# Three look-ups of the first pair from whole fp32 tables, their splits moved behind the first Gram products

## The diff under test

In pair 0 the tables 0, 1 and 2 (`RAW = 3`; 10, 8 and 8 blocks) are multiplied in full fp32, one product per block from `table_raw`, and need no split. They are rounded and split later: VectorE's splits stand between its one-hots of pair 1 behind the second copies of Gram blocks, ScalarE's roundings between its copies of the look-ups of pair 1, which takes the tables in the order 3 to 8, 0 to 2, 9. Tables are loaded in the order 0, 3, 1, 4, 2, 5, 6, 7, 8. One one-hot of pair 1 instead of two stands ahead of the first Gram blocks; the third look-up of pair 1 sums in a bank of the transposes. The 16 products at the start that fill the wait become 8. The loop over the pairs is unrolled, the one-hots become numbered chunks (a table that does not fit its buffer is made in two halves, in pairs 2 and 3), ids are loaded for two look-ups at a time, and the look-up slots of odd pairs stand 5 columns further in `features`.

```diff
+RAW = 3
+SPLIT_ORDER = tuple(range(RAW, K1H)) + tuple(range(RAW)) + (K1H,)
+LATER_TABLES = SPLIT_ORDER
+LATE_ROUNDS = (1, 2, 3, 6)
+LOAD_ORDER = (0, 3, 1, 4, 2, 5, 6, 7, 8)
-WARM_UP = 16
+WARM_UP = 8
+LOOKUPS = (
+    [(k, (0,)) for k in range(K1H)],
+    [(k, (1,)) for k in LATER_TABLES],
+) + tuple([(k, (s,)) for k in range(K1H + (s in EXTRA_PAIRS))] for s in range(2, PAIRS))
...
# VectorE
             def split_table(k):
+                if k < RAW:
+                    dve.wait_ge(chunk_multiplied, k + 1)
...
-                    begin, end = (EARLY, 2 * EARLY) if first else (0, ONEHOT_SLOTS)
+                begin, end = (1, 1 + ONEHOT_SLOTS) if first else (0, ONEHOT_SLOTS)
...
-                    for k in range(end, lookups(s + 1)):
-                        make_onehot(s + 1, k, False)
-                        if first and k == 5:
-                            split_table(K1H)
+                for n, c in enumerate(coming[end:]):
+                    make_onehot(c)
+                    if first and n < RAW:
+                        split_table(n)
+                    if first and c == chunks_of_pair(1)[-2]:
+                        split_table(K1H)
...
-            for k in range(K1H):
-                if k >= ONEHOT_SLOTS:
-                    make_onehot(0, k, True)
-                split_table(k)
-            for k in range(EARLY):
-                make_onehot(1, k, False)
-            over_pairs(dve, step)
+                make_onehot(k)
+            for k in range(RAW, K1H):
+                split_table(k)
+                make_onehot(k)
+            make_onehot(chunks_of_pair(1)[0])
+            for s in range(PAIRS):
+                step(s)
...
# ScalarE
+            def fill_features(s):
+                for i in range(lookups(s)):
+                    copy_lookup(s, i)
+                    if i == 0:
+                        place_dense(s)
+                    if s == 1 and i in LATE_ROUNDS:
+                        round_table(SPLIT_ORDER[K1H - RAW + LATE_ROUNDS.index(i)])
+                    copy_transposes(s, 0, groups_after(s, i))
...
# TensorE
+            def look_up(s, i):
+                k, pairs = LOOKUPS[s][i]
+                sums = lookup_sums(s, i)
+                whole = s == 0 and k < RAW
+                if whole:
+                    pe.wait_ge(table_loaded[k], 16)
+                elif s == 0 or s == 1:
+                    pe.wait_ge(table_split, parts_split(k))
...
+                        if whole:
+                            last_mm = pe.matmul(sums, table_raw[k][0:KROWS, kt, :], onehot_block(c, kt).bitcast(f32),
+                                                start=kt == 0, stop=kt + 1 == KTS[k])
+                            continue
```

More of the change, by code:

```diff
@@ L51 @@
 ONEHOT_SLOTS = 3
-ID_PARTS = ((0, 1), (1, 3), (3, 6), (6, 10))
+SLOT_BLOCKS = KTS[0:ONEHOT_SLOTS]
+EVEN_FIRST, ODD_FIRST = (4, 5, 6, 7, 8), (0, 1, 2, 3)
+SHIFT = 5
+EXTRA_AT = len(ODD_FIRST)
+DENSE_AT = EXTRA_AT + 1
+GATHERED_AT = DENSE_AT + 1
+EVEN_FIRST_AT = GATHERED_AT + NGATHER - 1
+TABLE_AT = {k: n for n, k in enumerate(ODD_FIRST)} | {k: EVEN_FIRST_AT + n for n, k in enumerate(EVEN_FIRST)} | {
+    K1H: EXTRA_AT}
+RAW = 3
[3 more added lines that the diff above has]
+LOAD_ORDER = (0, 3, 1, 4, 2, 5, 6, 7, 8)
 EARLY = 2
-WARM_UP = 16
+WARM_UP = 8
 NEIGHBOURS = FEATURES - 1
@@ L82, in is_extra, with plan_chunks, chunks_of, chunks_of_pair @@
 def is_extra(s):
-    return s in EXTRA_PAIRS if isinstance(s, int) else False
+    return s in EXTRA_PAIRS
 def extras_before(s):
-    return sum(p < s for p in EXTRA_PAIRS) if isinstance(s, int) else len(EXTRA_PAIRS)
+    return sum(p < s for p in EXTRA_PAIRS)
+LOOKUPS = (
+    [(k, (0,)) for k in range(K1H)],
+    [(k, (1,)) for k in LATER_TABLES],
+) + tuple([(k, (s,)) for k in range(K1H + (s in EXTRA_PAIRS))] for s in range(2, PAIRS))
 def lookups(s):
-    return K1H + is_extra(s)
+    return len(LOOKUPS[s])
 def lookups_before(s):
-    return K1H * s + extras_before(s)
+    return sum(lookups(p) for p in range(s))
+def plan_chunks():
+    chunks = []
+    for s, made in enumerate(LOOKUPS):
+        for i, (k, pairs) in enumerate(made):
+            begin = 0
+            while begin < KTS[k]:
+                room = [SLOT_BLOCKS[(len(chunks) + n) % ONEHOT_SLOTS] // len(pairs) for n in range(ONEHOT_SLOTS)]
+                left = KTS[k] - begin
+                count = next(n for n in range(1, 2 * ONEHOT_SLOTS) if sum((room * 2)[:n]) >= left)
+                size = min(room[0], -(-left // count))
+                chunks.append((s, i, begin, begin + size))
+                begin += size
+    return chunks
+CHUNKS = plan_chunks()
+def chunks_of(s, i):
+    return [c for c, chunk in enumerate(CHUNKS) if chunk[0:2] == (s, i)]
+def chunks_of_pair(s):
+    return [c for c, chunk in enumerate(CHUNKS) if chunk[0] == s]
+def plan_ids():
+    loads = [(0, 0, 1)]
+    for s, made in enumerate(LOOKUPS):
+        i = 1 if s == 0 else 0
+        while i < len(made):
+            both = i + 1 < len(made) and len(made[i][1]) + len(made[i + 1][1]) == 2
+            loads.append((s, i, i + 1 + both))
+            i += 1 + both
+    return loads
+ID_LOADS = plan_ids()
+ID_PLACES = 5
+ID_COLS = 2 * PAIR
+def load_width(n):
+    s, begin, end = ID_LOADS[n]
+    return sum(PAIR * len(LOOKUPS[s][i][1]) for i in range(begin, end))
+def ids_at(s, i):
+    n = next(n for n, (of, begin, end) in enumerate(ID_LOADS) if of == s and begin <= i < end)
+    begin = ID_COLS * (n % ID_PLACES) + PAIR * (i - ID_LOADS[n][1])
+    return n, begin, begin + PAIR * len(LOOKUPS[s][i][1])
+def groups_after(s, i):
+    late = groups(s) - lookups(s)
+    return range(max(i + late, 0) if i else 0, max(i + late + 1, 0))
+def first_slot(s):
+    return SHIFT * (s % 2)
 def groups(s):
@@ L133, in build @@
         table_hi = [sbuf(f"table_hi{k}", [128, KTS[k], D], f32r) for k in range(NTABLES)]
-        onehot = [sbuf(f"onehot{i}", [128, KTS[i], PAIR], f32r) for i in range(ONEHOT_SLOTS)]
-        ids = sbuf("ids", [128, NTABLES * PAIR], i16)
+        onehot = [sbuf(f"onehot{i}", [128, SLOT_BLOCKS[i] * PAIR], f32r) for i in range(ONEHOT_SLOTS)]
+        ids = sbuf("ids", [128, ID_PLACES * ID_COLS], i16)
         row_idx = sbuf("row_idx", [128, sum(KT_OF)], i32)
@@ L172, in build @@
         STAGED_KT = 512 // D
-        part_at = [(k, begin) for k in range(NTABLES) for begin in range(0, KTS[k], STAGED_KT)]
+        part_at = [(k, begin) for k in SPLIT_ORDER for begin in range(0, KTS[k], STAGED_KT)]
         def parts_of(k):
@@ L179, in parts_split @@
             return parts_of(k)[-1][0] + 1
-        first_banks = [0, 1, 4, 2, 3] * 2
-        bank_of = first_banks + [(0, 1, 4)[i % 3] for i in range(parts_split(K1H - 1) - len(first_banks))] + [0, 1]
-        STAGED = len(bank_of)
+        LATE = parts_split(K1H - 1)
+        bank_of = [0, 1, 4, 2, 3] + [(0, 1, 4)[n % 3] for n in range(LATE - 5)] + [
+            n % 2 for n in range(len(part_at) - LATE)]
         def staged_before(n):
@@ L193, in staged_hi, with lookup_sums, in_gram_bank, onehot_block @@
             return t_bank[bank_of[n] - 2][0:KROWS, 0:kt, :]
-        def lookup_bank(k):
-            return x_bank[k % 2] if k < K1H else g_bank[0]
+        def lookup_sums(s, i):
+            if (s, i) == (1, EARLY):
+                return t_bank[TBANKS - 1][:, 0:PAIR // TILE, :].rearrange("d f p -> d (f p)")
+            bank = g_bank[0] if in_gram_bank(s, i) else x_bank[i % 2]
+            return bank[:, 0:PAIR * len(LOOKUPS[s][i][1])]
+        def in_gram_bank(s, i):
+            return i == lookups(s) - 1 and lookups(s) % 2 == 0
+        def onehot_block(c, kt):
+            s, i, begin, end = CHUNKS[c]
+            width = PAIR * len(LOOKUPS[s][i][1])
+            return onehot[c % ONEHOT_SLOTS][0:KROWS, width * (kt - begin):width * (kt - begin + 1)]
         def transpose_banks(s, u):
-            return TBANKS - 1 if isinstance(s, int) and s == 0 and u == 0 else TBANKS
+            return TBANKS - 1 if s == 0 and u == 0 else TBANKS
         def numbers(kt):
@@ L206, in build @@
         gathered = [[sem(f"gathered{u}_{g}") for g in range(NGRP)] for u in range(2)]
-        ids_loaded = [sem(f"ids_loaded{i}") for i in range(len(ID_PARTS))]
+        ids_loaded = [sem(f"ids_loaded{i}") for i in range(ID_PLACES)]
         row_idx_made = sem("row_idx_made")
@@ L244, in build @@
         block = ctx.enter_context(nc.Block())
[L246 to L252, removed]
         def bank_blocks(u, i, j):
@@ L271, in _, with load_ids, load_ids_of @@
         def _(sp):
[L272 to L283, removed]
+            def load_ids(n):
+                if n >= ID_PLACES:
+                    s, _, end = ID_LOADS[n - ID_PLACES]
+                    sp.wait_ge(onehot_made, chunks_of(s, end - 1)[-1] + 1)
+                begin = sum(load_width(m) for m in range(n))
+                place, width = ID_COLS * (n % ID_PLACES), load_width(n)
```

(175 more changed lines are left out.)

43 lines of the change are left out of this document (18 added, 25 removed).

## The program it belongs to

```python
e = jnp.stack([tbl_0[ids[:, 0]], tbl_1[ids[:, 1]], ..., tbl_25[ids[:, 25]]], axis=1)
combined = jnp.concatenate([r_dense_output[:, None, :], e], axis=1)
interactions = jnp.einsum('bfd,bgd->bfg', combined, combined)     # Gram matrix, 27 x 27
iu, ju = jnp.triu_indices(27, k=1)
z = jnp.concatenate([r_dense_output, interactions[:, iu, ju]], axis=1)
h = jnp.concatenate([z, r_dense_output], axis=1)
h = jnp.maximum(h @ W_top1 + b_top1, 0.0)      # 607 -> 512
h = jnp.maximum(h @ W_top2 + b_top2, 0.0)      # 512 -> 256
y = h @ W_top3                                 # 256 -> 1
```

## Baseline

| | before |
|---|---|
| time, median of three | 366.76 us |
| profiled execution, its own time | 366.87 us |
| its span | 365.1 us |
| TensorE (PE) busy | 347.9 us (95%) |
| VectorE (DVE) busy | 247.2 us (68%) |
| ScalarE (ACT) busy | 185.7 us (51%) |
| GpSimd (POOL) busy | 256.5 us (70%) |
| granted TensorE clock | full in all of the span |

### Profiler output for the unedited kernel

The page is one execution under the profiler, slowest core; times in us unless marked ns, Lnnn a source line. Parts: engine busy times, 40 slices in busy tenths (PEclk is TensorE's granted clock), DMA queues, the critical chain, the costliest instruction groups (busy, mean ns, idle before and its releaser), DMA issues.

```text
span 365.1 us, 9935 instructions
## 1 busy us (share of the span) xinstructions
PE 347.9 (95%) x4090; PEld 323.7 (89%) x4090; DVE 247.2 (68%) x245; ACT 185.7 (51%) x383; POOL 256.5 (70%) x278
## 2 busy tenths in 40 slices
PE   6977788999999999999999999999999999999997
PEld 5876788998899988998899988998899988998886
DVE  6999978939589294956669294956669294963130
ACT  2898547355534545444644545444643545444553
POOL 5777777777777777777777777777777777777020
PEclk9999999999999999999999999999999999999999
DMA  6992733342142312432233411432133311312110
GB/s 189 371 337 77 252 102 91 89 124 59 52 121 59 126 52 61 123 101 75 59 92 85 128 53 50 125 94 83 50 92 87 122 56 52 108 53 59 41 25 2
DMA packets 21222, 36.28 MB, mean 99 GB/s; under 512 B 6712, under 2 KB 13322, under 8 KB 21194
## 3 DMA queue, kind: packets, MB, share of 16 engines
q0 software_dynamic: 8704, 17.62, 16.9%
q1 hardware_dynamic: 12490, 18.26, 15.9%
HBM read 32.71 MB, written 0.01 MB: 90 GB/s over the span
## 4 chain that ended last, share of the span: by engine, by line
PE 83%; DVE 9%; DMA 3%; issue 2%; ACT 1%; SPq 1%; DVEq 0%
PE x_bank L640 35%; PE g_bank L682 15%; PE x_bank L713 11%; PE t_bank L656 8%; PE x_bank L728 7%; DVE onehot L433 6%; PE x_bank L701 4%; DMA table_raw<-tbl 3%; DVE table_lo L421 3%; PE g_bank L640 1%; PE t_bank L728 1%; PE x_bank L734 1%; DVE blocks L447 1%; PE g_bank L713 1%; SPq L274 0%
## 5 line engine op out<-in xcount | busy, mean ns | idle before, releaser
L393 POOL DMA_INDIRECT rows<-tbl,index x268 | 253.7, 947 | 83.0 <-issue 78.9
L433 DVE TENSOR_TENSOR onehot<-ids,row_number 128x2048 fp32r<-128x2048 int16 (+1 forms) x74 | 178.7, 2469 | 18.8 <-PE x_bank L640 16.9
L640 PE MATMUL x_bank<-onehot,table_hi 128*128 128x256 f32 x624 | 154.9, 289 | 8.3 <-issue 4.4
L640 PE MATMUL x_bank<-onehot,table_lo 128*128 128x256 f32 x624 | 151.3, 283 | 0.0
L640 PEld LDWEIGHTS x_bank<-onehot,table_hi 128*128 128x128 f32 x624 | 119.4, 191 | 13.0 <-issue 12.1
L640 PEld LDWEIGHTS x_bank<-onehot,table_lo 128*128 128x128 f32 x624 | 119.7, 192 | 0.0
L565 ACT ACTIVATE features<-x_bank 128x256 f32<-128x256 f32 x72 | 45.7, 635 | 84.9 <-PE x_bank L640 84.0
L447 DVE COPY blocks<-g_bank 26x208 f32<-26x208 f32 x128 | 46.6, 364 | 56.2 <-PE g_bank L682 52.0
L682 PEld LDWEIGHTS g_bank<-features 128*58 128x58 f32 x2048 | 57.6, 133 | 9.3 <-issue 4.3
L682 PE MATMUL g_bank<-features 128*58 128x52 f32 x2048 | 61.3, 217 | 2.6 <-ACT features L517 1.5
L529 ACT ACTIVATE blocks<-g_bank 26x208 f32<-26x208 f32 x128 | 43.2, 338 | 24.1 <-PE g_bank L682 22.1
(11 more groups left out here) (45 smaller groups left out, 125.5 us busy)
## 6 DMA issues: line engine op xcount, KB each, us to landing
rows<-tbl,index POOLq DMA_INDIRECT x268, 2.5
table_raw<-tbl SPq DMA_DIRECT2D x6, 512.0 KB, 12.6
table_raw<-tbl SPq DMA_DIRECT2D x4, 640.0 KB, 12.7
ids<-ids_onehot SPq DMA_DIRECT2D x8, 256.0 KB, 3.8
ids<-ids_onehot SPq DMA_DIRECT2D x8, 192.0 KB, 3.4
ids<-ids_onehot SPq DMA_DIRECT2D x8, 128.0 KB, 3.3
dense_feature<-dense_t SPq DMA_DIRECT2D x8, 128.0 KB
dense<-dense_t SPq DMA_DIRECT2D x8, 128.0 KB, 2.5
```

The costliest lines, as they stand in the source:

```text
L393: pool.indirect_dma_start(out=rows[u][:, n, :], out_offset=None, in_=tables[GATHER_FIELDS[n]], in_offset=bass.IndirectOffsetOnAxis(ap=inde ...
L433: dve.tensor_tensor(onehot[k % ONEHOT_SLOTS][0:KROWS, :, :], ids[0:KROWS, PAIR * k:PAIR * (k + 1)].unsqueeze(1).broadcast_to([KROWS, KTS[k ...
L640: last_mm = pe.matmul(lookup_bank(k)[:, 0:PAIR], table[0:KROWS, kt, :], onehot[k % ONEHOT_SLOTS][0:KROWS, kt, :], start=kt + part == 0, st ...
```

## Forecast, written ahead of the run

VectorE was taken to bound the kernel to about 68 us, then TensorE. The first Gram product's 4 us gain, less 4.2 us of deferred splits and 1.5 us waiting, left the last look-up 0.4 us earlier: 366.2 us, range 363.6 to 368.6.

## Timing with the edit

The edit cost 1.3% of the run time.

The changed kernel takes 371.43 us (median of four runs, 371.37 to 371.60) against 366.71 us before on the same chip: ratio 1.0129, 95% interval 1.0111 to 1.0146, so 4.7 us slower. The profiled execution has a span of 369.8 us (365.1 before).

The account below looks back on a forecast made before the run.

Parts of the forecast that it names:

- VectorE bounds the kernel up to about 68 us, TensorE behind it, so only the moment of the first layer-1 product of pair 0 can move: Whole kernel: only TensorE's reaching that product, at 78.63 us, can move; some 286 us of products behind it stay.
- TensorE starts 5 us earlier and the first Gram product 4 us earlier: Pair 0: 4.2 us of splits and about half of 5.01 us of one-hots leave VectorE's work before the Gram products.
- The deferred splits give the time back: Pair 1: 4.2 us of splits stand between VectorE's late one-hots, with about 1.5 us of waiting for ScalarE's first rounding.
- The forecast's own gain of 0.4 us: End of pair 1's look-ups: the last look-up ends about 78 us, 0.4 us before its old place.
- That last one-hot ends at about 75.4 us: VectorE in pair 1: total work unchanged, the last one-hot ends at about 75.4 us, against 75.1 before.
- One-hots in halves change little where TensorE is full: Pairs 2 and 3: half-size one-hots change little, TensorE being busy for 42.86 of 43.00 us; no separate size given.
- The unrolled program changes little: Loop over the pairs: unrolling changes little where TensorE is full; no separate size given.
- The way to slower that was named: Pair 1: three roundings each stall VectorE and TensorE 1 us, giving 368.5 us; slower by over 0.2% had chance 0.28.

## Afterwards

### Why the prediction was wrong

The forecast was 366.2 us, practically no change, in a range up to 368.6 us; measured were 371.43 us, 4.7 us slower than before. The main cause is not in the three look-ups themselves but in two things that came with them. Moving the load of table 9 behind the ids of pair 1 cost 1.8 us: with that load alone put back the kernel took 369.59 us. Making one-hots of pairs 2 and 3 in halves cost 1.9 us: with every pair starting at the first one-hot buffer again, so that no table is made in halves, it took 369.57 us. With both repairs, whole one-hots and the stretch of pair 0's last gathers kept free of large loads, it took 367.65 us, 0.2% above the 366.95 us of the kernel before in the same comparison (366.71 us beside the changed kernel).

- **VectorE bounds the kernel up to about 68 us, TensorE behind it, so only the moment of the first layer-1 product of pair 0 can move.** Right for the first part: in the kernel with both repairs, leaving out most of VectorE's late splits in pair 1 brought 367.65 us down to 365.40. Wrong for the second: that product came 2.7 us later (81.18 us against 78.47), but 1.8 us more were lost in pairs 2 and 3. From pair 3 on the pairs take 41.3 us each as before.
- **TensorE starts 5 us earlier and the first Gram product 4 us earlier.** Right in kind. The first look-up starts at 9.4 us instead of 13.7, the first Gram product at 38.9 us instead of 42.1, 3.3 us earlier. The 26 full-fp32 products took 11.6 us, 0.45 us each (0.43 in the forecast). VectorE was ready for the Gram blocks even 5.7 us earlier and then stood idle for 1.84 us.
- **The deferred splits give the time back.** Right. The forecast was about 1.5 us of waiting for the first rounding; 1.44 us were measured. In the kernel with both repairs VectorE's last one-hot of pair 1 ends at 75.83 us, against a forecast of 75.4 and 75.08 before. So the rest of the change gains nothing: VectorE's work was moved from one end to the other of a stretch whose end VectorE sets. The forecast's own gain of 0.4 us was not in its sum either: in the changed kernel the first layer-1 product starts 3.05 us behind the end of that one-hot, which from 75.4 us gives 78.45, the old place.
- **That last one-hot ends at about 75.4 us.** This step failed for the changed kernel: it ended at 78.13 us. The sum had nothing for the DMA queue. In the new order the ids of pair 1, which wait for one-hots of pair 0, are issued ahead of table 9, whose load so went from 13.87 us to 35.83 us. With the layer weights behind it the DMA engines were full from 40 to 44 us and 96% busy from 44 to 48 us, the last gather of pair 0 landed 5.76 us after its issue, TensorE waited 2.5 us for rows, and VectorE 2.14 us for the Gram products behind them. With table 9's load alone put back the DMA engines were 40% busy from 44 to 48 us, and TensorE waited 0.4 us. Before the change the layer weights filled the same stretch (99 and 91%), but TensorE came to these rows 3.8 us later, and no wait for a gather shows. TensorE came earlier, the rows did not.
- **One-hots in halves change little where TensorE is full.** This step failed: they cost 1.9 us. TensorE was full only because three whole one-hots, 7.2 us of VectorE's work, were ready when it came out of the Gram products. With halves in the three buffers 5.1 us were ready, the rest had to be made while TensorE multiplied, and TensorE waited for VectorE. A busy share of 99.7% did not show how little slack it rested on.
- **The unrolled program changes little.** Nothing speaks against it: the kernel that is unrolled and has both repairs is 0.7 us above before, of which 0.4 us are there by the first layer-1 product of pair 0. Where the 0.06 us a pair behind it come from was not isolated.
- **The way to slower that was named**, each of three roundings stalling VectorE and TensorE by 1 us, is not what happened: VectorE waited for the first staging only.

### What to carry to other kernels

Work taken from one end of a stretch that one engine bounds and put at its other end gains nothing; ask first where that engine has slack. When a change reorders the waits of a DMA queue that issues in order (here SyncE's, where table 9's load moved by 22 us), follow each large load to its new start and ask what else needs the DMA engines then, small gathers above all. A pipeline that is full by its busy share can hang on a few microseconds of work made ahead; count how much the buffers hold in time, not in number of buffers.

### What the runs showed of the hardware that was not expected

A gather took 2.5 us before (the median of those whose landing the profile names). Beside bulk loads on another queue that kept the DMA engines full, one took 5.76 us in the changed kernel, and 6.13 us with the layer weights as the only bulk load, when table 9's load was put back. In the profile of the kernel whose one-hots alone are made whole again, one took 7.80 us. There TensorE stood idle for 2.08 us in one piece, and the granted clock then fell for a while: its mean was 0.76 and 0.82 in two stretches of 4 us, between full (2.4 GHz) and the lower of its two levels (1.2 GHz). TensorE's timeline, its busy times (the clock is the third number from the end) and the chain of that run:

```profile
45.83 0.94 PE L747 MATMUL t_bank<-ident,rows 128*128 128x128 f32 x4 [2.08 <-DMA rows<-tbl,index]
```

```profile
44.00:48.00 4.00, 2.17 (x11) 2.17 (x12) 4.00 (x2) 1.20 (x3) 2.86 (x4) 0.76 0.95 294
48.00:52.00 4.00, 4.00 (x31) 4.00 (x30) 1.52 (x2) 0.92 (x2) 3.08 (x4) 0.82 0.22 64
```

```profile
37.98 7.80 DMA rows<-tbl,index
...
46.77 3.62 PE x_bank L732 x20
```

A look-up of 20 products took 3.62 us there and 2.40 us at full clock. That execution took 370.45 us, the other three of the same kernel 369.10 to 369.64. In the profile of the changed kernel, whose longest wait for a gather was 1.38 us, the clock stayed full. So in one execution a late gather cost more than the wait itself.
